# Edge steps placed between and inside the counting tiles, in a two-layer graph kernel

### Which function is being tuned?

```python
# layer 0, graph attention: one score for each edge and head, then a softmax over each target's edges
msg = xl[src] + xr[dst]
act = jnp.where(msg > 0, msg, NEG_SLOPE * msg)
e = jnp.einsum('ehd,hd->eh', act, att)
...
# layer 0, linear attention: q, k, v of all nodes, then the output product
kv = jnp.einsum('bhtd,bhtm->bhdm', k, v)
...
# layer 1, graph: sums over neighbours, divided by the degree
agg = jax.ops.segment_sum(msg, edge_dst, num_segments=h.shape[0])
mean = agg * deg_inv[:, None]
```

### What was edited?

The loop of VectorE over a tile's units is split in two: the first two units, one edge step, the remaining units, one more edge step. The three values of the next tile are loaded one by one inside that second step, each behind an instruction that has been issued and ahead of the wait for it. The lower bound of a tile's units goes from 2 to 3. Counting takes 21 steps in place of 24 (two for each tile and one behind the last), the attention branch 50 in place of 48 (seven in each of the first two slabs, six in the others), the output stage 13 in place of 12; there no step stands ahead of the first remainder any more. GpSimd's scatters catch up one batch every seven in place of six.

```diff
@@ -47,9 +47,11 @@
     def __init__(self, eng, sem, base=0):
         self.eng, self.sem, self.base, self.count = eng, sem, base, 0
 
-    def __call__(self, ins):
+    def __call__(self, ins, beside=None):
         self.count += 1
         ins.then_inc(self.sem, 1)
+        if beside is not None:
+            beside()
         self.eng.wait_ge(self.sem, self.base + self.count)
 
 
@@ -159,15 +161,17 @@
 RING = 6
 AHEAD = 5
 LAG = 8
-CATCH = 6
-COUNT_BATCHES = 24
+CATCH = 7
+COUNT_BATCHES = 21
 E_N = 8
 EARLY = CHUNKS[2][0] // R
 DEEP = 3
 ROWS = 4
 TREE_END = 80
-SLAB_BATCHES = 6
-MIX_END = COUNT_BATCHES + SLAB_BATCHES * (D // (2 * HD))
+FULL_SLABS = 2
+EDGE_AFTER = (("q", 0), ("kv", 1), ("kv", 4), ("kv", 6), ("kv", 9), ("q", 2), ("pair", 0)), \
+    (("q", 0), ("kv", 2), ("kv", 5), ("kv", 8), ("q", 1), ("pair", 0))
+MIX_END = COUNT_BATCHES + sum(len(EDGE_AFTER[g >= FULL_SLABS]) for g in range(D // (2 * HD)))
 PAIRS = EDGES // (2 * R)
 KH = HID // P
 XW = HD + 2
@@ -645,7 +649,7 @@
     def left(self):
         return self.u < BATCHES
 
-    def step(self):
+    def step(self, beside=None):
 
         e, dve, u = self.edges, self.dve, self.u
         b, slot = u, u % RING
@@ -653,10 +657,10 @@
         gl, gr = e.gl[:, slot, :, :], e.gr[:, slot, :, :]
         score = e.e[:, b * EB:b * EB + EB, :]
         dve.wait_ge(e.s_g[slot], 32 * EB * (b // RING + 1))
-        link(dve.tensor_tensor(gl, gl, gr, ALU.add))
+        link(dve.tensor_tensor(gl, gl, gr, ALU.add), beside)
         link(dve.scalar_tensor_tensor(gl[:, :, 0:HID], gl[:, :, 0:HID], 0.0,
-                                      e.attb[:, :].unsqueeze(1).to_broadcast([P, EB, HID]), ALU.max, ALU.mult))
-        link(dve.tensor_reduce(score, gl[:, :, 0:HID].rearrange("p t (a d) -> p t a d", a=HEADS), AX.X, ALU.add))
+                                      e.attb[:, :].unsqueeze(1).to_broadcast([P, EB, HID]), ALU.max, ALU.mult), beside)
+        link(dve.tensor_reduce(score, gl[:, :, 0:HID].rearrange("p t (a d) -> p t a d", a=HEADS), AX.X, ALU.add), beside)
         dve.tensor_tensor(score, score, gl[:, :, HID:], ALU.add).then_inc(e.s_e, 1)
         self.u += 1
 
@@ -664,6 +668,7 @@
 HOTS_DEEP = 4
 GROUPS = (2 * PAIRS + HOTS_DEEP - 1) // HOTS_DEEP
 LAID = GROUPS * HOTS_DEEP // 2
+FEWEST = 3
 
 
 class Counts:
@@ -752,9 +757,9 @@
         link(dve.tensor_tensor(out_of[:, 1, :], of_pair, out_of[:, 1, :], ALU.subtract))
         dve.tensor_reduce(span[:, 0:1], out_of[:, 0, :], AX.X, ALU.min)
         link(dve.tensor_reduce(span[:, 1:2], out_of[:, 1, :], AX.X, ALU.max))
-        link(dve.tensor_scalar(span[:, 0:1], span[:, 0:1], float(GROUPS - 2), None, ALU.min))
+        link(dve.tensor_scalar(span[:, 0:1], span[:, 0:1], float(GROUPS - FEWEST), None, ALU.min))
         link(dve.tensor_tensor(span[:, 2:3], span[:, 1:2], span[:, 0:1], ALU.subtract))
-        dve.tensor_scalar(span[:, 2:3], span[:, 2:3], 1.0, 2.0, ALU.add, ALU.max).then_inc(self.s_num, 1)
+        dve.tensor_scalar(span[:, 2:3], span[:, 2:3], 1.0, float(FEWEST), ALU.add, ALU.max).then_inc(self.s_num, 1)
         dve.wait_ge(self.s_base, 1)
         link(dve.tensor_copy(span[:, 3:4], pm[0:T, 1, 2 * PAIRS:2 * PAIRS + 1]))
         dve.tensor_copy(self.span_i[:, :], span[:, :]).then_inc(self.s_span, 1)
@@ -785,9 +790,17 @@
         pe.matmul(pm[0:T, 1, 2 * PAIRS:2 * PAIRS + 1], before[:, :], span[:, 2:3], start=True, stop=True) \
           .then_inc(self.s_base, 1)
 
+    SPAN = (0, 0, GROUPS - FEWEST), (2, FEWEST, GROUPS), (3, 0, T * GROUPS)
+
+    def span_value(self, eng, t, i):
+        c, lo, hi = self.SPAN[i]
+        return eng.value_load(self.span_i[t:t + 1, c:c + 1], min_val=lo, max_val=hi)
+
     def spans(self, eng, t):
-        return [eng.value_load(self.span_i[t:t + 1, c:c + 1], min_val=lo, max_val=hi)
-                for c, lo, hi in ((0, 0, GROUPS - 2), (2, 2, GROUPS), (3, 0, T * GROUPS))]
+        return [self.span_value(eng, t, i) for i in range(len(self.SPAN))]
+
+
+EARLY_UNITS = 2
 
 
 def count_phase(nc, ident, at, deg_inv, heavy, counts, edges, begun, run):
@@ -834,16 +847,26 @@
                 dve.wait_ge(counts.s_span, 1)
                 dve.wait_ge(counts.s_local, T)
                 todo = edges.turns(dve, 0)
+
+                def sources(lo, base, i):
+                    for j in range(TURN):
+                        q = (lo + i) * (TURN // 2) + j // 2
+                        dve.wait_ge(s_used, TURN * (base + i) + j + 1)
+                        dve.tensor_scalar(hot_s[:, j, :], node[:, :], ends[:, 0, j % 2, bass.ds(q, 1)], None,
+                                          ALU.is_equal).then_inc(s_hot, 1)
+
+                now = spans(dve, 0)
                 for t in range(T):
-                    lo, num, base = spans(dve, t)
-                    with dve.Fori(0, num) as i:
-                        for j in range(TURN):
-                            q = (lo + i) * (TURN // 2) + j // 2
-                            dve.wait_ge(s_used, TURN * (base + i) + j + 1)
-                            dve.tensor_scalar(hot_s[:, j, :], node[:, :], ends[:, 0, j % 2, bass.ds(q, 1)], None,
-                                              ALU.is_equal).then_inc(s_hot, 1)
-                    while todo.u < COUNT_BATCHES * (t + 1) // T:
-                        todo.step()
+                    lo, num, base = now
+                    with dve.Fori(0, EARLY_UNITS) as i:
+                        sources(lo, base, i)
+                    todo.step()
+                    with dve.Fori(EARLY_UNITS, num) as i:
+                        sources(lo, base, i)
+                    now = []
+                    todo.step(lambda: now.append(counts.span_value(dve, t + 1, len(now))) if t + 1 < T else None)
+                while todo.u < COUNT_BATCHES:
+                    todo.step()
                 dve.wait_ge(s_cp, T)
                 link(dve.tensor_reduce(deg_inv[:, :], deg[:, :, :], AX.X, ALU.add))
                 link(dve.tensor_reduce(over[:, :], deg_inv[:, :], AX.X, ALU.max))
@@ -1430,7 +1453,6 @@
 NC = len(CHUNKS)
 QW = CHUNKS[0][1]
 WCHUNKS = 6
-EDGE_AFTER = (("q", 0), ("kv", 2), ("kv", 5), ("kv", 8), ("q", 1), ("pair", 0))
 W_ORDER = (4, 5, 0, 1, 2, 3)
 BANKS = 7
 
@@ -1693,7 +1715,7 @@
                         middle(*flat[i - 1])
                     if i >= 2 and not first:
                         finish(*flat[i - 2])
-                    if todo is not None and i < len(flat) and flat[i][1:] in EDGE_AFTER:
+                    if todo is not None and i < len(flat) and flat[i][1:] in EDGE_AFTER[flat[i][0] >= FULL_SLABS]:
                         todo.step()
                 if run is not None:
                     run.leave(dve)
@@ -2086,11 +2108,8 @@
                     for c in range(WC):
                         split(0, c)
                 todo = edges.turns(dve, MIX_END) if edges is not None else None
-                for _ in range(2):
-                    if todo is not None:
-                        todo.step()
                 for k in range(begun, KD):
-                    if todo is not None and k in (1, 4, 7):
+                    if todo is not None and k in (2, 5, 7):
                         todo.step()
                     dve.wait_ge(s_phi, k + 1)
                     dve.tensor_tensor(act_lo[:, k, :], whole_part(k), act_hi[:, k, :].bitcast(F32),
@@ -2113,7 +2132,7 @@
                            .then_inc(s_out, 1)
                         if turned is not None and g == NSLAB - 1 and t:
                             turned.vector(dve, t - 1)
-                        if todo is not None and i in ((5, 9), (1, 4, 6, 9), (1, 4, 6, 9), (2, 5, 8))[g] and todo.left():
+                        if todo is not None and i in ((1, 3, 5, 7, 9), (1, 3, 5, 7, 9), (), ())[g] and todo.left():
                             todo.step()
                 while todo is not None and todo.left():
                     todo.step()
```

### What does the profiler show before the change?

The page is one execution under the profiler, slowest core; times in us unless marked ns, Lnnn a source line. Parts: engine busy times, 40 slices in busy tenths (PEclk is TensorE's granted clock), DMA queues, the critical chain, the costliest instruction groups (busy, mean ns, idle before and its releaser), DMA issues. The chain is left out here.

```text
span 2930.8 us, 51474 instructions
## 1 busy us (share of the span) xinstructions
PE 2675.1 (91%) x19570; PEld 2519.8 (86%) x19570; DVE 1608.3 (55%) x3190; ACT 960.6 (33%) x1941; POOL 793.4 (27%) x772
## 2 busy tenths in 40 slices
PE   6677899999896998699979999899999999999788
PEld 6455799999795997588869999899998999999577
DVE  7677677787735886655553222354546332225655
ACT  4466433333203553244431000333434120001243
POOL 0567777777711332122200000000000001100054
PEclk9888999999995998799989999999999999999889
DMA  8833433433749773478753111111213662224382
GB/s 242 284 110 106 116 115 104 119 101 92 216 114 213 196 196 107 110 195 209 186 128 92 46 31 51 37 55 31 61 31 104 181 158 86 65 63 124 119 281 75
DMA packets 202069, 362.93 MB, mean 124 GB/s; under 512 B 33654, under 2 KB 135246, under 8 KB 200595
## 3 DMA queue, kind: packets, MB, share of 16 engines
q1 hardware_dynamic: 165733, 278.89, 32.7%
q0 software_dynamic: 36112, 80.96, 10.7%
HBM read 272.97 MB, written 98.15 MB: 127 GB/s over the span
## 5 line engine op out<-in xcount | busy, mean ns | idle before, releaser
L180 PE MATMUL mix_bank<-sums_w_hi,layer_act_hi 128*125 128x256 f32 x1280 | 359.8, 281 | 0.0
L181 PE MATMUL mix_bank<-sums_w_lo,layer_act_hi 128*125 128x256 f32 x1280 | 359.2, 281 | 0.0
L182 PE MATMUL mix_bank<-sums_w_hi,layer_act_lo 128*125 128x256 f32 x1280 | 358.7, 280 | 0.0
L3193 POOL TENSOR_TENSOR sage_add<-sage_add,sage_bias 125x256 f32<-125x256 f32 x40 | 29.4, 736 | 1192.9 <-DMA sage_add<-resid 1192.8
L181 PEld LDWEIGHTS mix_bank<-sums_w_lo,layer_act_hi 128*125 128x125 f32 x1280 | 237.8, 186 | 0.2
L182 PEld LDWEIGHTS mix_bank<-sums_w_hi,layer_act_lo 128*125 128x125 f32 x1280 | 237.9, 186 | 0.0
L180 PEld LDWEIGHTS mix_bank<-sums_w_hi,layer_act_hi 128*125 128x125 f32 x1280 | 237.7, 186 | 0.1
L571 POOL DMA_INDIRECT scored_ring<-xl,edge_idx x168 | 177.0, 1054 | 180.3 <-issue 136.0
L580 POOL DMA_INDIRECT scores<-edge_e,edge_idx x168 | 173.7, 1034 | 68.9 <-issue 49.2
L571 POOL DMA_INDIRECT scored_ring<-xr,edge_idx x168 | 171.3, 1019 | 51.2 <-issue 50.0
L933 PE MATMUL count_pa<-count_hot_s,count_hot_d 125*125 125x416 bf16 (+1 forms) x624 | 139.8, 388 | 26.6 <-DVE count_hot_s L843 24.7
(11 more groups left out here) (638 smaller groups left out, 8643.9 us busy)
## 6 DMA issues: line engine op xcount, KB each, us to landing
ffn_raw<-in_L_ffn_w_dram SPq DMA_DIRECT2D x16, 2048.0 KB, 12.9
scores<-targets_hole SPq DMA_DIRECT2D x40, 546.9 KB
ffn_raw<-in_L_ffn_W_dram SPq DMA_DIRECT2D x16, 1024.0 KB
gat_sc<-scores SPq DMA_DIRECT2D x6, 2187.5 KB
lasting_raw<-in_L_mix_w_qkv_dram SPq DMA_DIRECT2D x24, 512.0 KB, 3.9
scored_ring<-scores SPq DMA_DIRECT2D x4, 2187.5 KB
layer_slab<-in_L_gnn_W_neigh_dram SPq DMA_DIRECT2D x7, 1024.0 KB
layer_slab<-in_L_gnn_W_self_dram SPq DMA_DIRECT2D x7, 1024.0 KB
```

What stands on the lines that cost most here:

```text
L180: pe.matmul(out, lhs[0], rhs[0], start=first, stop=False)
L181: pe.matmul(out, lhs[0], rhs[1], start=False, stop=False)
L182: return pe.matmul(out, lhs[1], rhs[0], start=False, stop=last)
```

### What were the times without the change?

| | |
|---|---|
| Median of 3 runs | 2932.93 us (2923.61 to 2933.2) |
| Profiled execution: its time, its span | 2932.5 us, 2930.8 us |
| TensorE busy | 2675.1 us (91%) |
| VectorE busy | 1608.3 us (55%) |
| ScalarE busy | 960.6 us (33%) |
| GpSimd busy | 793.4 us (27%) |
| Counting: first and last one-hot row of sources on VectorE | 98.8 and 308.0 us |
| Attention branch: first and last product of its banks on TensorE | 324.7 and 741.7 us |

### What was expected?

The prediction took VectorE to set the pace in counting. It summed 14 (loads) + 4.5 (fewer steps) - 2 (ScalarE's limit) + 4 (output stage) to about 20 us gained, so 2912 us, range 2900 to 2926 us.

### Did it help?

Change in run time: -0.63%.

| | before | after |
|---|---|---|
| Median (lowest to highest), 11 runs each | 2930.35 us (2914.03 to 2936.82) | 2908.59 us (2900.94 to 2919.91) |
| Ratio to before, 95% interval | | 0.9937 (0.9923 to 0.995) |
| Profiled execution: its time, its span | 2932.5 us, 2930.8 us | 2919.91 us, 2918.1 us |
| Counting: first to last source row on VectorE | 98.8 to 308.0: 209.2 us | 99.2 to 290.0: 190.8 us |
| First product of the attention branch to the clearing of the output banks | 325.9 to 747.5: 421.6 us | 308.3 to 731.2: 422.9 us |

What follows compares the result with a forecast made beforehand.

Steps and rivals of the forecast that it cites:

- the loads: Counting, VectorE's gap ahead of each tile: loading beside running instructions puts about 28 us at stake, some 14 us kept.
- fewer steps: Counting, ahead of the last tile's rows: two edge steps fewer, 2.26 us each, gain 4.5 us.
- the output stage: Output stage: TensorE's single 4.7 us wait for a remainder behind two steps goes, about 4 us net gained.
- what comes back: Counting, tile ends: ScalarE, whose copies TensorE waits for, limits the gain and takes back only some 2 us.
- loop entries of 0.5 us: Counting: twice as many loop entries, about 0.5 us each by estimate, one reason to keep only half the loads' gain.
- Attention branch: Attention branch: TensorE busy 104.72 of 105 us, VectorE 73.48, so two more steps cost nothing.
- The rival: Counting: the gap is loop entry; second entries cost 30 us against some 9 gained, about 2954 us; chance of slower 0.06.

### Why was the prediction right?

The total was right: 2912 us were predicted, 2908.59 measured. Right too was where it would come from: VectorE's loads behind a counting tile held TensorE up, and hiding them pays. The terms were not. The prediction added 14 us for the loads, 4.5 for fewer steps and 4 in the output stage, and took 2 off; two gains and what comes back were all put too small, and one gain has the wrong sign. That these errors cancel is luck.

- **The main cause.** All of the gain lies in counting: its source rows took 190.8 us in place of 209.2. VectorE's gap behind a counting tile, two or three edge steps and then three register loads, was longer than TensorE's own end of the tile (last products, ScalarE's copy), and TensorE stood 24.7 us without rows. Taking the loads out of that gap, alone and in the kernel before, brought this wait to 7.6 us, the rows to 182.6 us and the kernel to 0.9915 of its time (2898.48 us). With the fewer steps on top, one loop and both steps behind the tile, the wait was 1.4 us, the rows took 168.7 us and the ratio was 0.9883. The split, which puts one of the two steps inside the tile, takes 22.1 us of that back. In this stretch the loads alone beat the whole change by 8.2 us, or by 5.2 against a second kernel with the same counting code; in the total (0.9937) the two intervals overlap.
- **Two thirds of it are shorter products.** TensorE's wait for rows fell only from 24.7 to 20.1 us by the whole change. TensorE was busy 159.8 us of the stretch before and 147.6 us after, for the same products; its mean granted clock rose from 0.83 to 0.91. The prediction had no term for this. In all the kernels whose gap was shortened the clock is higher, 0.85 to 0.95; that the shorter idle stretches raised it is argued, since no kernel separates the two.
- **The loads were mis-sized.** The prediction kept 14 of 28 us, for fear of loop entries of 0.5 us and of loads that outlast their cover. No row gave the 0.5 us; in most tiles the idle time ahead of a loop is 0.17 to 0.18 us. The Trainium skill, page "Advanced Engine Details and Errata", section "Control Flow Timing", gives about 108 ns for a compare-and-branch; the idle time measured here is more than one of these, and what else an entry holds no run shows. Loads did outlast their cover, but in two tiles only: VectorE's idle time ahead of the rows fell by 24.4 us (35.1 to 10.7), and 4.7 us came up inside the steps that carry the loads.
- **What comes back was mis-sized most.** The prediction gave 2 us to waits behind ScalarE's copies at tile ends, since ScalarE is busy only some 13 us for a tile of 19. The busy share was the wrong thing to read: what counts is that TensorE cannot start a tile before that copy. TensorE's own waits for the copies did not grow (22.8 to 22.0 us); what came back lies elsewhere. VectorE, back after one step, fills the four-row ring and waits for TensorE 1.6 to 3.9 us in each of nine tiles; its waits for TensorE rose from 20.1 to 29.6 us. The step that was moved into the tile left a place where it was covered, and inside the tile TensorE runs out of rows during it. With both steps behind the tile, the two loops and the loads as in the change, TensorE's wait for rows was 2.1 us in place of 20.1, the rows took 169.8 us in place of 190.8 and the kernel 0.9891 of the time before: the split takes back 21 us of what the loads gave. With the loads left at the tile's head it is the other way round: there the split gains 12.4 us (198.9 to 186.5). So the two do not add up: once the loop is split, moving the loads gains nothing that can be read (186.5 us with them at the head, 190.8 and 187.8 with them inside a step).
- **Fewer steps were mis-sized.** Predicted 4.5 us, by two steps of 2.26 us. With the loop and the loads put back, so that only numbers and places of the steps differ, the rows took 198.9 us, 10.3 less than before. In that kernel it is three steps fewer, not two, and each is worth 3.4 us rather than its length: TensorE waits 7.1 us less for rows, 2.4 for each step, is busy 2.3 us less at a granted clock of 0.85 against 0.83, and waits 0.9 us less for copies.
- **Attention branch: right.** Two more steps cost at most 1.3 us of 421.6, and the branch took 420.1 to 422.9 us in all eight kernels, with 48 steps or with 50.
- **Output stage: the sign was wrong.** Predicted 4 us gained, from a wait of 4.7 us. Of it 2.6 us stayed, now for ScalarE's rounding that feeds the first remainder. And ten steps set close together in the first two slabs outran their gathers: one step waited 5.6 us for them, with a weight's remainder (`sums_w_lo`) queued behind it, and TensorE stood 3.4 us. The stage took 135.6 us, 3.2 more than before; with its old places put back alone it took 132.3. It took 133.2 to 137.4 us in the five kernels with the new places and 131.4 to 132.4 in the three with the old ones.
- **The rival** (the gap is the loop entry, so a second entry doubles it) is out, by the 0.17 us, and by two loops with both steps behind them, whose rows took 169.8 us against 168.7 with one loop.

### What carries over to other kernels?

Before moving work out of a gap, measure how long the other side would be busy with its own affairs in that gap: work that fits under it was free there (two edge steps here), and one of them put inside the tile cost some 2 us a tile. Two changes that shorten the same gap do not add up; test each alone, since the better of them may beat both. A busy share does not show this, the place of the waits does: here waits of 1.6 to 3.9 us at one spot of each tile meant that an engine came back too early, and scattered ones below 1 us that the two kept pace. To see what a change gave, split the time of the engine that the stage ends on into busy time and its waits, each by what ended it.

### What was not expected of the hardware?

Three loads from SBUF into registers, together with a loop entry, held VectorE 2.06 to 5.29 us, where the loop entry alone took 0.17 to 0.18 us in most tiles. Beside running instructions of 0.69 us most loads vanish, but not in the first 50 us of counting, when the table of scores is still being filled and the DMA share is 0.97 to 0.98 (0.39 to 0.40 later): one step with loads lasted from 120.10 to 125.13 us of after, with 0.85, 0.99 and 0.76 us of idle time ahead of its second, third and fourth instruction, where later ones took 2.5 us. ScalarE's three loads behave alike: in after they hold it 1.47 to 1.49 us in the later tiles and 4.40 to 4.74 us in the two that end within those 50 us. Whether the transfers slow the loads was not tried.

The products of counting have two lengths in the records: a mean of 344 ns from 218 to 224 us of before, where the granted clock is 1.00, and of 539 ns from 212 to 216 us, where it is 0.50 (1.2 in place of 2.4 GHz) behind an idle stretch. Over the stage their mean was 388 ns before, 365 ns after and 355 ns in the kernel with one loop and the loads inside a step. In before the clock is at the lower level for some us at the start of all ten tiles, in after of five. It does not follow the sum of the waits: with the loop and the loads put back TensorE waited less for rows than after (17.6 against 20.1 us), and its products took 383 ns. There only 0.7 to 1.3 us of products lie between the wait for the copy and the wait for rows at a tile's start; in after another 4.6 us and more of products do.
